# Grouping the indirect stores of token rows in a mixture-of-experts transformer layer

### Which function is being tuned?

```python
x = layernorm(x + attention(x))            # 16 heads of 16, rotary, ALiBi
logits = x @ routing_W.T + expert_bias
act = sqrt(softplus(logits))
top_vals, top_idx = top_k(act, 2)
combine = sum(one_hot(top_idx, 8) * top_vals[..., None], axis=-2)
hdn = silu(einsum('nd,edh->enh', x, rW1) + rb1)
y = einsum('enh,ehd->end', hdn, rW2) + rb2
routed = einsum('ne,end->nd', combine, y)
shared = silu(x @ sW1 + sb1) @ sW2 + sb2
x = layernorm(x + shared + routed)
```

### What does the change do?

The table of places of the eight stores is changed: the first two now stand at 78, the next two at 79, and so on to 81, in place of one each from 78 to 83 and two at 84. The operations and their order among themselves are the same. The loop that reads the table is shown too.

```diff
-SCATTER = (78, 79, 80, 81, 82, 83, 84, 84)
+SCATTER = (78, 78, 79, 79, 80, 80, 81, 81)
```

### Where does the old version spend its time?

How to read it: one execution, slowest core, us unless ns; L and a number is a source line. 1 busy time by engine, 2 the same in 40 slices (tenths; PEclk the granted TensorE clock), 3 DMA queues, 4 the chain that set the end, 5 groups by cost and what they waited for, 6 DMA issues and landing times.

```text
span 1595.5 us, 33003 instructions
## 1 busy us (share of the span) xinstructions
PE 1458.6 (91%) x11110; PEld 791.3 (50%) x11110; DVE 1145.1 (72%) x2632; ACT 1022.8 (64%) x1742; POOL 717.1 (45%) x654
## 2 busy tenths in 40 slices
PE   7988999999999999999999999999898898988777
PEld 4433444444444445555555544455455554545545
DVE  7676878787877897666666777778775677634677
ACT  1366766676767667777777757676675586666434
POOL 2333353635445453642525353535466434363551
PEclk8699999999999999999999999999999999969998
DMA  7436333434344435555545343455576567468652
GB/s 204 131 91 184 107 115 113 121 103 123 116 134 116 118 107 157 165 151 168 178 148 183 117 129 90 143 149 157 184 236 202 168 202 228 122 194 256 214 158 81
DMA packets 176390, 242.00 MB, mean 152 GB/s; under 512 B 58024, under 2 KB 94975, under 8 KB 176223
## 3 DMA queue, kind: packets, MB, share of 16 engines
q1 hardware_dynamic: 145786, 181.18, 38.8%
q0 software_dynamic: 10752, 29.37, 5.8%
q10 hardware_dynamic: 19684, 29.33, 5.3%
HBM read 152.53 MB, written 91.44 MB: 153 GB/s over the span
## 4 chain that ended last, share of the span: by engine, by line
PE 66%; DVE 16%; issue 5%; DMA 4%; SPq 3%; ACT 3%; another core or an unknown queue 2%; POOL 1%; ACTq 0%; DVEq 0%; POOLq 0%
PE pS L661 19%; PE pV L703 13%; PE pG L727 7%; DVE negm L952 5%; PE pG L736 4%; PE pG L830 4%; PE pS L667 3%; PE pG L749 3%; PE pG L838 3%; PE pG L822 2%; PE pG L811 2%; PE pT L682 2%; PE pT L688 1%; DVE x L1259 1%
## 5 line engine op out<-in xcount | busy, mean ns | idle before, releaser
L952 DVE TENSOR_REDUCE negm<-pS 128x1 f32<-128x512 f32 x1024 | 659.9, 683 | 291.0 <-PE pS L667 244.6
L1404 ACT ACTIVATE ee<-pT,slp 128x512 f32<-128x512 f32 x1024 | 650.6, 684 | 240.4 <-PE pT L688 214.9
L661 PE MATMUL pS<-ka,qa 62*128 62x512 f32 x1024 | 478.5, 502 | 65.3 <-DVE negm L952 44.9
L682 PE MATMUL pT<-qa,ka 64*128 64x512 f32 x1024 | 478.7, 501 | 4.3 <-ACT ee L1404 3.6
L661 PEld LDWEIGHTS pS<-ka,qa 62*128 62x128 f32 x1024 | 195.8, 191 | 328.2 <-issue 303.2
L703 PE MATMUL pV<-ee,vv 128*32 128x512 f32 (+1 forms) x2048 | 290.2, 640 | 0.0
L667 PE MATMUL pS<-mAB,tri 64*128 64x64 bf16 x2048 | 241.6, 199 | 0.0
L688 PE MATMUL pT<-mAB,tri 64*128 64x64 bf16 x2048 | 239.0, 198 | 0.0
L1591 POOL TENSOR_TENSOR raw<-raw,rope 128x512 f32<-128x512 f32 x61 | 78.0, 1278 | 305.6 <-DVE sh L992 305.1
L682 PEld LDWEIGHTS pT<-qa,ka 64*128 64x128 f32 x1024 | 194.6, 190 | 16.1 <-issue 12.8
L667 PEld LDWEIGHTS pS<-mAB,tri 64*128 64x128 bf16 x2048 | 118.6, 98 | 140.9 <-issue 108.8
(11 more groups left out here) (199 smaller groups left out, 2142.8 us busy)
## 6 DMA issues: line engine op xcount, KB each, us to landing
d_part<-parts SPq DMA_DIRECT2D x63, 512.0 KB, 2.8
qa<-d_part SPq DMA_DIRECT2D x378, 64.0 KB
wb<-in_wb SPq DMA_DIRECT2D x77, 256.5 KB
xg<-d_x SPq DMA_DIRECT2D x77, 256.0 KB
d_y<-yb ACTq DMA_DIRECT2D x77, 256.0 KB
ka<-d_part SPq DMA_DIRECT2D x128, 128.0 KB
xT<-in_xT SPq DMA_DIRECT2D x16, 512.0 KB
ka<-d_part SPq DMA_DIRECT2D x128, 64.0 KB
```

Of the source, the lines that this page charges most:

```text
L661: e.matmul(pS[:, k, :], qa[g % 4][r, i, t * 128:t * 128 + 128].bitcast(F32R), ka[g % 4][r, i, :].bitcast(F32R), start=True, stop=False)
L682: e.matmul(pT[:, k, :], ka[g % 4][r, i, kt * 128:kt * 128 + 128].bitcast(F32R), qa[g % 4][r, i, :].bitcast(F32R), start=True, stop=False)
L952: e.tensor_reduce(negm[:, g % 2, j, t + k:t + k + 1], pS[:, k, :], AX, ALU.max, negate=True).then_inc(s_max, 1)
L1404: e.activation(ee[:, k, d % 7, :], pT[:, k, :], ACT.Exp, scale=slp[:, 6, h:h + 1]).then_inc(s_exp, 1)
```

### How fast was the old version?

| | before |
|---|---|
| median of three runs | 1592.58 us |
| the profiled execution's own time | 1597.34 us |
| its span | 1595.5 us |
| granted TensorE clock, mean | 0.952 |
| TensorE busy | 1458.6 us (91%) |
| VectorE busy | 1145.1 us (72%) |
| ScalarE busy | 1022.8 us (64%) |
| GpSimd busy | 717.1 us (45%) |
| DMA, mean | 152 GB/s |

### What happened to the run time?

Change in run time: +3.8%.

The changed kernel takes 1652.02 us (median of 8 runs, 1647.44 to 1657.94); the kernel before, beside it, 1591.71 us (8 runs, 1588.34 to 1593.79). The ratio is 1.0383, with a 95% interval of 1.0366 to 1.0401: slower by 60 us, where 1593.5 us was forecast. The profiled executions span 1645.9 and 1595.5 us.

The account below looks back on a forecast made before the run. The prediction took TensorE, 91% busy, to bound the kernel. It summed 1592.6 us before, plus 1.4 us for ScalarE's later copy, minus 0.5 us, to 1593.5 us, in a range of 1587 to 1600 us.

Parts of the forecast that it names:

- The change removes nothing: GpSimd's 112 stores: 1.01 us each before and after, only their place in its order moves; nothing is saved.
- What waits for the stores is nearly nothing: VectorE's sum into x1 waited 1.0 us once in the run, so earlier landings give back about 1 us.
- One more store ahead of the subtraction: First query half's rotation on GpSimd: ScalarE's copy into raw waits up to 1.27 us more; 1.4 us passed on over 14 batches.
- The rotation five places later: Later rotations on GpSimd lose a store ahead of them and come about 1 us sooner, with nobody waiting.
- The rows of a group land sooner: At the three group ends, rows land some 4 us sooner and the first gathered block of each group with them.
- the way to 1588 us: Rival: rows and first blocks land sooner and TensorE's order packs better, 1588 us; faster by over 0.2% got chance 0.2.
- The 0.5 us: Amount subtracted in the forecast's sum, after naming gains from earlier landings of about 1 us and something at the group ends.

### Why was the prediction wrong?

The main cause, shown: GpSimd's indirect stores, issued back to back, make TensorE's results reach VectorE and ScalarE late, and the change makes the streak six long in place of four. In places 17 to 20 of the 32 that a batch takes, 14 batches lose 57 us between them; all the rest of the run gives 7 us back, and the profiled executions differ by 50 us, the medians by 60. The longest streak orders nearly all that was measured: two, 0.5% faster than the kernel before; four with one more store ahead of it, 0.6% slower; six, 3.8%; six with a quarter of each row, 3.3%; seven, 3.3% (its interval, 2.9 to 3.7%, just overlaps that of six, 3.7 to 4.0%). With the six stores kept and one short operation of GpSimd put after the second and the fourth of them, the kernel was 0.4% slower. The exception had stores in pairs and four operations of GpSimd's own among them: 3.0% slower, but it lost nothing in places 17 to 20 and 51 us in places 23 to 25, where VectorE waited for the last stores to land.

Point by point:

- The change removes nothing, only the stores' place in GpSimd's order moves: right. 112 stores, 1.0 us each, in both.
- What waits for the stores is nearly nothing: right as a reading, 1.0 us in one wait, and the wrong question. The prediction priced a store by its own time on GpSimd and by who waits for its data. It had no term for what issuing stores in a row does to engines that don't wait for them. This is the step that failed, and the whole of the loss lies in it, but for what the next point names.
- One more store ahead of the subtraction that ends the first rotation delays ScalarE's copy by up to 1.27 us, and 1.4 us of it in all is passed on: the mechanism is there and about as small as said. The copy's wait grew from 4.9 to 15.9 us. With that delay taken away and seven stores in a row, the kernel was 3.3% slower than before; with that delay kept and pairs of stores, 0.5% faster.
- The rotation five places later loses a store ahead of it and comes about 1 us sooner: wrong in sign. Places don't hold GpSimd back. It runs its stream as soon as it may, and in the kernel before the four stores of places 15 to 18 already went out at 1.3 us from each other. With six there, the rotation starts 7.4 us after place 17 does (300.15 - 292.73) in place of 3.8 us (292.51 - 288.75). Nobody waits for it: with four multiplications in place of four of the stores it came as late in most batches, and those places took 146 us over the 14 batches, less than the 159 of before.
- The rows of a group land sooner, and its first block with them, as the way to 1588 us: no gain of this kind was singled out. The other 28 places gave back 13 us over the 14 batches, 7 us net of what was lost ahead of them and behind. The 0.5 us that the forecast's sum takes off stands on no row of its own.

How the 4.1 us a batch come about, in one batch of the changed kernel's trace with six stores from 292.76 to 299.16: the result of the score matmul started at 296.07 was taken by VectorE at 299.69, that of its neighbour of 296.48 at 301.89, where 0.6 and 0.8 us are the medians. The scores have two halves of a tile, each used again only when VectorE has taken it, so TensorE waited 2.5 us ahead of its next score matmul, at 300.53. After that the granted clock fell to its lower level, from 303.1 to 306.5: 0.89 over these places, against 1.00. Over the run the mean granted clock is 0.941, before 0.952: about 194 us (0.059 x 2 x 1645.9) at the lower level of 1.2 GHz in place of 153 us (0.048 x 2 x 1595.5). In places 17 to 20 of the 14 batches alone, the lower level lasted 64 us in place of 18. At half speed the 41 us do the work of 20, and TensorE's busy time grew by about as much (21.6 us). So, as an estimate, some two fifths of the 50 us are the price of the lower clock behind the gaps, and the rest is the gaps.

Ruled out as the cause: the bytes stored. With 64 numbers of each row in place of 256 the kernel was as slow (1656.8 us).

It isn't only the stores, and it isn't only these places. In the kernel before, with six indirect gathers in a row in place 5, a score result was taken 5.9 us after its matmul's start; no run changed the gathers, so this stands on the trace alone. Over that whole trace 11 of the 32 score matmuls with four or more indirect DMAs around their start were taken late (over 2.5 us after it, with VectorE idle for over 1 us), and none of the 935 with two or fewer. But where a streak falls seems to matter to the loss: with four stores in a row in both, places 17 to 20 took 159 us, and 175 us when the streak ended 1.3 us later.

What stays open is how the DMAs reach TensorE. Word the other way isn't late. In the next batch of the changed kernel, while its sixth store was drawn (377.66 to 378.63), VectorE's maximum ended at 378.18 and the matmul that waited for it started 0.15 us later:

```profile
...
378.32 0.46 PE L661 MATMUL pS<-ka,qa 62*128 62x512 f32 x1 [1.80 <-DVE negm L952]
...
```

The trace can't say whether the matmuls ran late or whether only the word that they were done came late: a matmul's end in it is a model. The Trainium skill tells what the drawn end is, in "Perfetto Trace Analysis", section "Tensor Engine Instruction (MATMUL, LD_WEIGHTS)": it is estimated from the instruction's size, and the semaphore update comes after it. By that rule, the trace agrees: the matmul of 296.07 is drawn 0.50 us long, and its result was taken 3.6 us after its start. No run here separated the number of stores in a row from the number of rows or descriptors in them, and none moved a streak of stores to where TensorE does other work.

### What carries over to other kernels?

An indirect store on GpSimd isn't priced by its 1 us and by its waiters alone: look for how many of them go out back to back, in the timeline and not in the program's schedule, since an engine with nothing to wait for closes the gaps of a schedule by itself. Two in a row, with another operation of GpSimd behind them, cost nothing here, and six cost 4.1 us a batch on average. When an experiment's time points one way, read the stretch in question before believing it: one kernel here, with stores in pairs and extra work on GpSimd, was nearly as slow as the changed one for a different reason.

### What did the runs show of the hardware that was not expected?

- In the batch read, six indirect stores of 128 rows, 1.27 us from start to start, put off VectorE's taking of matmul results by 3 to 5 us, and ScalarE took its own as late (299.79, beside VectorE's 299.69); four put it off by 1.6 us (2.2 in place of 0.6); two by nothing that shows. Beside six gathers in a row a result was as late (5.9 us from start to taking). It depends neither on the bytes of a row (256 or 1024) nor on GpSimd being busy as such (with four tensor operations of 1.3 us in the same places these took 146 us, before 159).
- A store is drawn as long with a quarter of the bytes: median 971 ns with rows of 256 bytes, 970 ns with 1024. The Trainium skill explains it in "Perfetto Trace Analysis", section "DMA Instruction — SWDGE (GPSIMD)": the drawn end is that of writing the descriptors and not of moving the data. The two medians agree with it.
- The stores' own landing is far behind: with the last one started at 310.87, VectorE could go on at 315.27, 4.4 us later.
